# Row maxima written straight into the stacked queries by ScalarE

## What was changed

ScalarE writes ten rows, two of ones and eight of maxima, from partition 96 of the stacked queries, and writes the same ten rows to both pairs of the group in one instruction. The stacked queries and keys have 106 rows instead of 102; the ones in the keys pick each head's two rows out of the eight. `ct` and the transfers are gone, `attend` waits for the copy, and three waits are added on the sync queue in place of the order that the removed waits gave. The diff in full:

```diff
--- before.py
+++ after.py
@@ -43,7 +43,7 @@
 
 
 
-ROW_HI, ROW_HI2, ROW_LO, ROW_ONE, ROW_MAX, ROWS = 0, 32, 64, 96, 98, 102
+ROW_HI, ROW_HI2, ROW_LO, ROW_ONE, ROW_MAX, ROWS = 0, 32, 64, 96, 98, 106
 
 WQ, WK, WV, WP, FR, FK, FV = range(7)
 NW = 7
@@ -126,8 +126,7 @@
         ql = sb("ql", [P, KC, T])
         xq = sb("xq", [P, 2, G, T], F32R)
         nmax = sb("nmax", [P, J, 4])
-        cs = sb("cs", [P, J, 2, 4])
-        ct = sb("ct", [8, T])
+        cs = sb("cs", [P, J, ROWS - ROW_ONE])
 
         e = sb("e", [P, 10, T])
         osb = sb("osb", [P, T])
@@ -166,7 +165,6 @@
 
         b_ready, b_read, c_steps, cs_ready, ct_ready, ct_copied = sems(
             "b_ready b_read c_steps cs_ready ct_ready ct_copied")
-        max_placed = sems("max_placed0 max_placed1")
 
         a_ready, e_ready, o_ready, o_copied, on_t_ready, o_steps, on_ready = sems(
             "a_ready e_ready o_ready o_copied on_t_ready o_steps on_ready")
@@ -203,6 +201,8 @@
         def _(sp):
             def load_x(t, par):
 
+                wait(sp, xn1_ready, t - 1)
+                wait(sp, xb_ready, t - 1)
                 sp.dma_start(x_in[:, par], x_rows[t]).then_inc(x_landed[par], 16)
 
             def load_context(b):
@@ -210,6 +210,7 @@
                 sp.dma_start(cx[:, :, 0:M], context[b]).then_inc(cx_in, 16)
 
             def stack_queries(t, par):
+                wait(sp, a_ready, EXPS * (t - 1))
                 wait(sp, qh_ready, KC * (t + 1))
                 for row, src in ((ROW_HI, qh[:, :, :].bitcast(F32)), (ROW_HI2, qh[:, :, :].bitcast(F32)), (ROW_LO, ql)):
                     if src is ql:
@@ -218,24 +219,12 @@
                         sp.dma_start(xq[row:row + 32, par, r:G:4, :].bitcast(F32),
                                      src[32 * r:32 * r + 32, :, :]).then_inc(stacked, 16)
 
-            def place_maxima(t, par, gr):
-                wait(sp, ct_copied, GROUPS * t + gr + 1)
-                for g in range(2):
-                    sp.dma_start(xq[ROW_MAX:ROWS, par, 2 * gr + g, :].bitcast(F32),
-                                 ct[4 * g:4 * g + 4, :]).then_inc(max_placed[g], 16)
-
             def one_round(t, b, par, finish, prepare):
                 if prepare:
-                    load_x(t + 2, par)
                     if par == 1:
                         load_context(b)
-                place_maxima(t, par, 1)
-                place_maxima(t, par, 2)
-                if prepare:
+                    load_x(t + 2, par)
                     stack_queries(t + 1, 1 - par)
-                place_maxima(t, par, 3)
-                if prepare:
-                    place_maxima(t + 1, 1 - par, 0)
 
             for t in range(2):
                 load_x(t, t)
@@ -243,7 +232,6 @@
             sp.wait_ge(zeroed, 1)
             load_context(0)
             stack_queries(0, 0)
-            place_maxima(0, 0, 0)
             rounds(one_round)
 
             for hf in range(2):
@@ -351,7 +339,7 @@
             def maxima_transposed(m):
                 pe.wait_ge(cs_ready, m + 1)
                 for j in range(J):
-                    last = pe.transpose(ps_b[0:8, 0, P * j:P * j + P], cs[:, j].rearrange("p g q -> p (g q)"), ident)
+                    last = pe.transpose(ps_b[0:ROWS - ROW_ONE, 0, P * j:P * j + P], cs[:, j], ident)
                 last.then_inc(ct_ready, 1)
 
             def attend(t, par, first, last):
@@ -359,8 +347,8 @@
 
                 for n in range(first, last + 1):
                     gr, k = n // 5, n % 5
-                    if k in (0, 2):
-                        pe.wait_ge(max_placed[k // 2], 16 * (GROUPS * t + gr + 1))
+                    if k == 0:
+                        pe.wait_ge(ct_copied, GROUPS * t + gr + 1)
 
                     wait(pe, e_ready, EXPS * t + ((-1, 0, -2)[n] if n < 3 else n - 2))
                     if k < 4:
@@ -605,10 +593,13 @@
                     done.then_inc(kt_copied, 1)
 
             def maxima_copy(m):
-                for placed in max_placed:
-                    wait(act, placed, 16 * m)
+
+                t, gr = m // GROUPS, m % GROUPS
+                rows_ = ROWS - ROW_ONE
                 act.wait_ge(ct_ready, m + 1)
-                nc.scalar.activation(ct[:, :], ps_b[0:8, 0, :], ACT.Copy).then_inc(ct_copied, 1)
+                nc.scalar.activation(xq[ROW_ONE:ROWS, t % 2, 2 * gr:2 * gr + 2, :],
+                                     ps_b[0:rows_, 0, :].unsqueeze(1).broadcast_to([rows_, 2, T]),
+                                     ACT.Copy).then_inc(ct_copied, 1)
 
             def exponentials(t, first, last):
                 for n in range(first, last + 1):
@@ -888,8 +879,9 @@
 
             def split_maxima(m):
                 dve.wait_ge(b_read, UNITS * (m + 1))
-                by_head = nmax[:, :, :].rearrange("p j q -> p (j q)")
-                high, low = (cs[:, :, :, :].rearrange("p j g (a s) -> p (j g a) s", s=2)[:, :, s] for s in range(2))
+                by_head = nmax[:, :, :]
+                high, low = (cs[:, :, ROW_MAX - ROW_ONE:].rearrange("p j (q s) -> p j q s", s=2)[:, :, :, s]
+                             for s in range(2))
                 dve.tensor_copy(high.bitcast(F32R), by_head).then_inc(c_steps, 1)
                 dve.wait_ge(c_steps, m + 1)
                 dve.tensor_tensor(low.bitcast(F32R), by_head, high, ALU.subtract).then_inc(cs_ready, 1)
@@ -1002,6 +994,7 @@
                 if finish:
                     gate_values(t - 1, 1)
 
+            dve.memset(cs[:, :, 0:ROW_MAX - ROW_ONE], 1.0)
             dve.memset(spare[:, :], 0.0).then_inc(gated, 2)
             norm1_statistics(0, 0, 1)
 
@@ -1034,10 +1027,12 @@
             assert steps.n == Q_STEPS
             dve.wait_ge(w_steps, 4)
 
-            for j in range(2):
-                dve.memset(ks[:, :, j, ROW_MAX + 2 * j:ROW_MAX + 2 * j + 2], 1.0)
+            for g in range(2):
+                for j in range(2):
+                    row = ROW_MAX + 4 * g + 2 * j
+                    dve.memset(ks[:, g:G:2, j, row:row + 2], 1.0)
             for k in range(4):
-                row = ROW_MAX + 2 * (k % 2)
+                row = ROW_MAX + 2 * k
                 last = dve.memset(ksr[SLOT * k:SLOT * k + SLOT, :, row:row + 2], 1.0)
             last.then_inc(w_steps, 1)
             dve.wait_ge(w_steps, 5)
```

## The computation

```python
q = layernorm_heads(layernorm(x) @ Wq.T) * SCALE
k = layernorm_heads(ctx @ Wk.T)
v = ctx @ Wv.T
attn = softmax(einsum('bhnd,bhmd->bhnm', q, k), axis=-1)
x = x + einsum('bhnm,bhmd->bhnd', attn, v) @ Wp.T + bp
# then the feed-forward block on layernorm(x):
x = x + sigmoid(xr @ W_r.T) * (relu(xk @ W_k.T) ** 2 @ W_v.T)
```

## Baseline

| | |
|---|---|
| time, median of 3 runs | 527.76 us (523.1 to 527.91) |
| the profiled execution | 520.33 us, span 518.5 us |
| TensorE matmuls busy | 417.6 us (81%) |
| VectorE busy | 335.7 us (65%) |
| ScalarE busy | 283.2 us (55%) |
| chain that ended last, by engine | PE 55%, DVE 22%, ACT 14%, DMA 3% |
| ScalarE's copy of the maxima | 32 times, 18.8 us, 587 ns each |
| transfers of the maxima | 64, 8 KB each |

### One profiled run, no edit

How to read it: one execution, slowest core, us unless ns; L and a number is a source line. 1 busy time by engine, 2 the same in 40 slices (tenths; PEclk the granted TensorE clock), 3 DMA queues, 4 the chain that set the end, 5 groups by cost and what they waited for, 6 DMA issues and landing times.

```text
span 518.5 us, 6374 instructions
## 1 busy us (share of the span) xinstructions
PE 417.6 (81%) x2096; PEld 268.0 (52%) x2096; DVE 335.7 (65%) x930; ACT 283.2 (55%) x529; POOL 127.6 (25%) x146
## 2 busy tenths in 40 slices
PE   1616787899679989997779999997899899889656
PEld 1313353456346756664356656574357656545524
DVE  5796356458975685659966685479845866752423
ACT  3214254437556496638556587457374776486143
POOL 6453000101731122204432303216221304102210
PEclk9956599799989999999989999999799999999858
DMA  7005105010500105200502032302302050100101
GB/s 251 1 10 111 43 1 123 4 53 3 123 3 31 55 13 112 96 3 1 123 1 84 2 81 44 96 2 53 72 1 83 3 124 3 42 3 2 42 0 40
DMA packets 16608, 25.11 MB, mean 48 GB/s; under 512 B 2240, under 2 KB 8768, under 8 KB 16576
## 3 DMA queue, kind: packets, MB, share of 16 engines
q1 hardware_dynamic: 14720, 19.20, 15.2%
q0 software_dynamic: 1040, 3.67, 2.1%
q10 hardware_dynamic: 816, 1.84, 0.9%
HBM read 7.40 MB, written 4.19 MB: 22 GB/s over the span
## 4 chain that ended last, share of the span: by engine, by line
PE 55%; DVE 22%; ACT 14%; DMA 3%; issue 2%; SPq 2%; POOL 0%; POOLq 0%; DVEq 0%; ACTq 0%
PE ps_w L276 8%; PE ps_b L347 7%; PE ps_o L383 5%; PE ps_o L380 4%; ACT e L618 4%; PE ps_a L368 4%; PE ps_w L418 4%; DVE nmax L885 3%; PE ps_w L285 3%; PE ps_w L269 3%; PE ps_w L316 3%; PE ps_w L287 3%; PE ps_w L286 3%; PE ps_w L331 3%; PE ps_a L372 2%
## 5 line engine op out<-in xcount | busy, mean ns | idle before, releaser
L885 DVE TENSOR_REDUCE nmax<-ps_b 128x2 f32<-128x308 f32 x256 | 110.4, 472 | 58.4 <-PE ps_b L347 54.6
L347 PE MATMUL ps_b<-kb,xq 98*128 98x308 f32 x256 | 83.7, 387 | 17.3 <-DVE nmax L885 12.8
L618 ACT ACTIVATE e<-ps_a 128x512 f32<-128x512 f32 x160 | 84.8, 613 | 20.1 <-PE ps_a L372 10.8
L347 PEld LDWEIGHTS ps_b<-kb,xq 98*128 98x128 f32 x256 | 47.2, 197 | 56.3 <-DVE nmax L885 38.1
L368 PE MATMUL ps_a<-xq,kb 102*128 102x512 f32 x128 | 47.4, 452 | 13.9 <-ACT e L618 10.2
L622 ACT ACTIVATE osb<-ps_o 128x512 f32<-128x512 f32 x32 | 19.1, 597 | 51.3 <-PE ps_o L383 51.3
L1084 POOL TENSOR_TENSOR nm<-mv,minus_one 128x4 f32<-128x4 f32 x17 | 3.3, 196 | 168.1 <-DVE mv L803 168.1
L1117 POOL TENSOR_TENSOR qh<-xd,ot 128x1024 fp32r<-128x1024 f32 x7 | 16.5, 2355 | 97.9 <-ACT ot L666 79.2
L901 DVE RECIPROCAL rl<-ps_o 128x16 f32<-128x16 f32 x32 | 8.2, 256 | 46.8 <-PE ps_o L391 46.8
L418 PE MATMUL ps_w<-xk,w 128*128 128x512 f32 x64 | 33.1, 645 | 6.2 <-DVE ql L835 3.2
L368 PEld LDWEIGHTS ps_a<-xq,kb 102*128 102x128 f32 x128 | 23.0, 193 | 28.2 <-ACT e L618 20.3
(11 more groups left out here) (135 smaller groups left out, 888.1 us busy)
## 6 DMA issues: line engine op xcount, KB each, us to landing
xq<-qh SPq DMA_DIRECT2D x64, 128.0 KB, 2.4
x_in<-x SPq DMA_DIRECT2D x9, 512.0 KB, 3.5
xq<-ql SPq DMA_DIRECT2D x32, 128.0 KB, 2.4
out<-rt POOLq DMA_DIRECT2D x7, 512.0 KB, 3.4
w<-weights ACTq DMA_DIRECT2D x1, 1024.0 KB, 9.7
xq<-ct SPq DMA_DIRECT2D x64, 8.0 KB
cx<-context SPq DMA_DIRECT2D x4, 154.0 KB, 3.5
w<-weights ACTq DMA_DIRECT2D x1, 512.0 KB, 5.2
```

What stands on the lines that cost most here:

```text
L347: pe.matmul(ps_b[:, u % 2, 0:2 * M].rearrange("p (a m) -> p a m", a=2), xq[0:ROW_MAX, par, g, P * j:P * j + P], kb[0:ROW_MAX, t // 2 % 2, ...
L618: nc.scalar.activation(e[:, n % 10, :], ps_a[:, n % 3, :], ACT.Exp).then_inc(e_ready, 1)
L885: dve.tensor_reduce(nmax[:, u // 2, 2 * (u % 2):2 * (u % 2) + 2], ps_b[:, u % 2, 0:2 * M].rearrange("p (a m) -> p a m", a=2), AX_X, ALU.ma ...
```

## Measured

New time over old: 1.0078, so slower.

The change made the kernel slower: 527.87 us (median of 20 runs, 523.8 to 530.79) against 523.85 us (20 runs, 520.4 to 530.49). The ratio is 1.0078, with an interval of 1.0056 to 1.0100. Of 523.85 us that is 4.1 us more, between 2.9 and 5.2. Every ratio here is worked out from the fast runs alone, so further on it need not be the quotient of the two medians beside it, which are over all runs.

A forecast was written before the change was run, and what follows sets the result against it. TensorE, 81% busy, was taken to mostly set the pace, its 9.7 us of waits for the transfers bounding the gain. A 4.5 us copy cost against 4.3 us saved and perhaps 0.5 us from stacking gave 527.0 us, between 521.5 and 532.5.

The forecast's parts named there:

- The copy would cost in ten places: Longer ScalarE copy of the maxima: costs ahead of query projections (7 rounds) and at the third group's copy (3 rounds).
- Each place would cost 0.45 us: Copy writing 1024 columns instead of 512: 1.04 us against 0.59, 0.45 us more at 7 and 3 places, 4.5 us.
- Three removed transfers: Transfers of maxima on the chain, first group (1.95 us), two last-round groups (1.87, 1.86): 5.7 less 1.35 leaves 4.3 us.
- An earlier start of stacking: Stacking would start earlier without the transfers: perhaps 0.5 us gained.
- The strongest way to the other side: All 28 steady-round copies pay 0.45 us, delaying next scores or exponentials: 536 us; chance 0.12 for slower by over 1%.
- the first term: The longer ScalarE copy's cost where ScalarE is waited for: 0.45 us at each place, 4.5 us.

## Looking back

### Why the prediction was wrong

The main cause of the measured outcome is that ScalarE's copy of the row maxima occupies ScalarE longer, in ten places where TensorE or the next exponentials wait for what ScalarE does right behind it. From the start of the copy to the start of the instruction behind it the time rose from 0.50 to 1.04 us, and each of the ten stretches from copy to copy grew by 0.61 to 0.65 us, 6.2 us in all. With a copy of half the columns in the changed kernel the loss was gone (ratio to the kernel before 0.9999, 0.9960 to 1.0037); with nothing but a copy of twice the columns in the kernel before, it was 1.0137 (1.0071 to 1.0203). The removed transfers, less the longer copies in their place, gave back only 1.35 us. The prediction was 527.0 us from a base of 527.76 us, so next to no change; measured were 527.87 us against 523.85, 0.78% slower (0.56% to 1.00%). That is within the 1% that it held likeliest, but clear of zero. That 527.0 us lies so near 527.87 us is luck: the base, a median of three runs, was 3.9 us above the median of twenty.

- **The copy would cost in ten places, seven ahead of the query projections and three where the third group's copy is on the chain.** Right, both in number and in place. With the copies of the second and third group alone halved, the time was 0.9951 (0.9917 to 0.9986) of that of the kernel before, although 16 copies stayed long.
- **Each place would cost 0.45 us, 4.5 us in all.** The size was off: it was 0.62 us, 6.2 us in all. The step took the duration of a copy of 1024 columns less that of one of 512, and that term was nearly right: 0.42 us, as the doubled copy in the kernel before showed by itself. The step missed a second term of 0.20 us. The changed kernel's copy reads from partition 0 and writes from 96, and such a copy doesn't overlap with its neighbours on ScalarE. With the copy written to partitions 96 to 103 and all else unchanged, the kernel before took 1.0067 (1.0024 to 1.0111) times as long, and each of the ten stretches grew by 0.18 to 0.21 us.
- **Three removed transfers would give 5.7 us, less 1.35 us for the longer copies, 4.3 us.** This is the step that failed most: less the longer copies they gave 0.96 us, 0.18 us and a loss of 0.41 us, 0.73 us together. The transfers were on the chain that ended last, but beside each ran other work of nearly the same length. At the first, the next scores need the PSUM bank that the longer copy empties. At the second, VectorE's division and row statistics ran almost as long. At the third, ScalarE was busy until 0.1 us before the exponential that seemed to wait for the transfer. The duration of a link in the chain says what ended last, not how much earlier the next one could have begun. The chain held a fourth such transfer, 2.71 us in the last group of the first round, which the sum left out.
- **An earlier start of stacking would give perhaps 0.5 us.** No earlier start showed: in the first round the stacking of the next block's queries begins 6.95 us ahead of the fourth group's copy in the kernel before and 6.98 us in the changed one. The 0.62 us that were gained behind that copy come from the fourth transfer, which the next `attend` no longer waits for, so the size of this term came out right by luck.
- **The strongest way to the other side: all 28 copies of the steady rounds would pay, 536 us.** It didn't happen. In the steady rounds the stretches from a first or fourth group's copy to the next copy, compared where TensorE's granted clock was 1.00 in both kernels, grew by no more than 0.13 us, and with only those 16 copies long the loss was gone.

In sum the forecast had 4.5 - 4.3 - 0.5 = -0.3 us; the terms as measured are 6.2 - 0.73 - 0.62 = 4.85 us, the last for the fourth transfer.

For the size of the first term there is also a page: the Trainium skill, "ScalarE: Activation LUTs", section "What ACT_TABLE_LOAD costs", states 0.833 ns for each column of an ACTIVATE and an overlap of about 93 ns between two that follow each other. The traces agree with both: 1012 less 587 ns for 512 columns is 0.83 ns each, and the instruction behind the copy of the kernel before began 0.09 us before its end.

### What to carry to other kernels

When a transfer is taken out and an engine does its work instead, price the engine's longer occupancy wherever something queues behind it, not only where the transfer was waited for. Before a wait on the chain is counted as a gain, look up in the timeline what else ended just before it: here three transfers with 5.7 us on the chain, less what the longer copy cost in their place, were worth 0.73 us. An instruction that both widens and moves its data across partitions should be counted by the start of the instruction behind it, not by its own duration.

### What the runs showed of the hardware

A ScalarE instruction that reads from partition 0 of PSUM and writes to partition 96 of SBUF takes no longer by itself (0.58 to 0.59 us for 512 columns, as before), but the instruction behind it starts only when it has ended: 0.61 us after its start instead of 0.50. It also started later behind its own predecessor, 0.62 to 0.63 us after it instead of 0.58. The two copies behind it took 1.08 us together instead of 1.05. These three shifts add up to 0.18 to 0.19 us, nearly all of the 0.20. All six kernels agree: 0.50 and 0.92 us from the copy to the instruction right behind it without the displacement (512 and 1024 columns), 0.61 and 1.04 us with it.

What makes it so was not isolated further; a displacement to partition 32 or 64, two displaced instructions in a row, or an instruction that both reads and writes from partition 96, was not tried. The Trainium skill, "VectorE: DVE Perf Modes", section "Two Vector instructions with no wait between them", states for VectorE that an instruction is held until all earlier ones have finished when its output starts in another group of 32 partitions than the last output to that memory. What the kernel before with its copy written to partitions 96 to 103 measured on ScalarE, on both sides of that copy, is of the same kind.
